# Row loads of the expert blocks issued four blocks ahead, with weight and token number copied out of the row

### Which function is being tuned?

```python
gate_scores = softmax(einsum('btd,ed->bte', x, Wg))
topk_val, topk_idx = top_k(gate_scores, 2)
topk_val = topk_val / (topk_val.sum(-1, keepdims=True) + EPS)
comb = (one_hot(topk_idx, E) * topk_val[..., None]).sum(-2)
for e in range(E):
    h = einsum('btd,hd->bth', x, W1[e]) + b1[e]
    a, b = split(h, 2, axis=-1)
    g = a * sigmoid(b)
    out = out + (einsum('bth,dh->btd', g, Wo) + bo) * comb[..., e:e + 1]
```

### Which lines change?

The load of block b + 4 stands where that of block b stood, and the first slot issues blocks 0 to 4. ACT copies the token number and weight (two values of each row) into a ring `meta` of 16 places, and DVE reads the weight from there. A row buffer is used again once ACT and POOL have read it (three semaphores), no longer once the result has been stored.

```diff
+        meta = sb("meta", [P, 16, 2])
...
-        XR, XS = 11, 4
+        XR, XS, AHEAD = 11, 4, 4
...
+        meta_set = sem("meta_set")
...
             def block_slot(m, j, steady):
-                b, jb, live, past = block_of(m, j, 0, steady)
-                if live:
-                    if past(XR):
-                        g_out_done(sp, b - XR)
-                    src = sp.value_load(tab_row[0:1, bass.ds(b, 1)], min_val=0, max_val=ROWS - BR)
-                    sp.dma_start(xrow[b % XR], routed_x[bass.ds(src, BR)]).then_inc(xrow_in[b % XR], 16)
+                at = m * 3 + j
+                for b in range(AHEAD + 1) if at == 0 else [at + AHEAD]:
+                    if b < NB:
+                        if b >= XR:
+                            sp.wait_ge(meta_set, b - XR + 1)
+                            sp.wait_ge(x_lo_done, b - XR + 1)
+                            sp.wait_ge(row_id_set, b - XR + 1)
+                        src = sp.value_load(tab_row[0:1, bass.ds(b, 1)], min_val=0, max_val=ROWS - BR)
+                        sp.dma_start(xrow[b % XR], routed_x[bass.ds(src, BR)]).then_inc(xrow_in[b % XR], 16)
...
                     act.copy(xsplit[:, b % XS, 0:D], xrow[b % XR][:, 0:D]).then_inc(x_hi_done, 1)
+                    if past(16):
+                        act.wait_ge(g_ready, b - 15)
+                    act.copy(meta[:, b % 16], xrow[b % XR][:, D:XW]).then_inc(meta_set, 1)
...
                     dve.wait_ge(lin_biased, b + 1)
+                    dve.wait_ge(meta_set, b + 1)
                     if past(4):
                         g_out_done(dve, b - 4)
-                    dve.scalar_tensor_tensor(out=grow[:, b % 4], in0=lin[:], scalar=xrow[b % XR][:, D + 1:XW], in1=sig[:, jb],
+                    dve.scalar_tensor_tensor(out=grow[:, b % 4], in0=lin[:], scalar=meta[:, b % 16, 1:2], in1=sig[:, jb],
                                              op0=ALU.mult, op1=ALU.mult).then_inc(g_ready, 1)
```

### Where does the old version spend its time?

How to read it: one execution, slowest core, us unless ns; L and a number is a source line. 1 busy time by engine, 2 the same in 40 slices (tenths; PEclk the granted TensorE clock), 3 DMA queues, 4 the chain that set the end, 5 groups by cost and what they waited for, 6 DMA issues and landing times.

```text
span 723.6 us, 11962 instructions
## 1 busy us (share of the span) xinstructions
PE 626.1 (87%) x3157; PEld 441.1 (61%) x3157; DVE 606.3 (84%) x997; ACT 260.2 (36%) x680; POOL 528.1 (73%) x457
## 2 busy tenths in 40 slices
PE   6999999989898998998976407999999989939894
PEld 5788877868786877786855203444444434418884
DVE  2799999999999899999998634998888878736994
ACT  1225352433433442434323402333333333312554
POOL 3687869898999898989894544676666666637771
PEclk9999999999999999999997557999999999978998
DMA  6220200303113112131144134776687676759962
GB/s 211 81 72 17 87 30 23 118 30 116 42 48 103 44 44 104 41 102 41 37 162 158 59 126 124 199 201 187 190 189 192 182 184 182 183 194 388 342 211 88
DMA packets 86927, 92.85 MB, mean 128 GB/s; under 512 B 45229, under 2 KB 69549, under 8 KB 85838
## 3 DMA queue, kind: packets, MB, share of 16 engines
q1 hardware_dynamic: 72958, 59.75, 28.3%
q0 software_dynamic: 8816, 27.21, 11.2%
q10 hardware_dynamic: 5088, 5.12, 2.1%
HBM read 49.50 MB, written 33.24 MB: 114 GB/s over the span
## 4 chain that ended last, share of the span: by engine, by line
issue 32%; POOL 27%; DVE 20%; PE 12%; DMA 4%; SPq 2%; ACT 1%; POOLq 1%; DVEq 0%; ACTq 0%
DVE ps_o L1091 12%; POOL sprod L844 8%; POOL routed_g L907 7%; PE ps_s L510 5%; POOL w_raw L919 3%; POOL w_lo L858 2%; POOL w_raw L897 2%; POOL routed_x L803 2%; DMA xtok<-w_raw 1%; POOL row_id L898 1%; DMA sprod<-routed_g 1%; DMA routed_g<-vprod,row_id 1%; DVE onorm L1116 1%; PE ps_t L608 1%; PE ps_kv L608 1%
## 5 line engine op out<-in xcount | busy, mean ns | idle before, releaser
L510 PE MATMUL ps_s<-sprod,eye 128*128 128x256 f32 x1024 | 232.5, 386 | 15.7 <-POOL sprod L844 13.5
L844 POOL TENSOR_TENSOR sprod<-qt,kv 128x4096 f32<-128x4096 f32 (+1 forms) x32 | 222.4, 6949 | 25.8 <-ACT kv L710 22.3
L510 PEld LDWEIGHTS ps_s<-sprod,eye 128*128 128x128 f32 x1024 | 195.3, 193 | 50.5 <-POOL sprod L844 17.1
L1091 DVE TENSOR_REDUCE ps_o<-vprod 128x256 f32<-128x4096 f32 x32 | 141.3, 4417 | 0.0
L1034 DVE TENSOR_TENSOR vprod<-ps_p,kv 128x4096 f32<-128x4096 f32 x32 | 141.3, 4415 | 0.0
L907 POOL DMA_INDIRECT routed_g<-vprod,row_id x71 | 71.1, 1002 | 28.4 <-issue 15.1
L803 POOL DMA_INDIRECT routed_x<-x,posi x60 | 60.3, 1005 | 35.6 <-POOL x L815 18.5
L682 ACT COPY ot<-ps_t 128x256 f32<-128x256 f32 x32 | 11.9, 372 | 149.8 <-PE ps_t L529 109.5
L897 POOL TENSOR_TENSOR w_raw<-kv,w_raw 128x256 bf16<-128x256 f32 x47 | 31.2, 665 | 39.9 <-ACT w_raw L749 39.8
L919 POOL TENSOR_TENSOR w_raw<-sprod 128x512 f32<-128x512 f32 x32 | 39.9, 1268 | 8.2 <-DMA sprod<-routed_g 6.7
L608 PE MATMUL ps_kv<-w_hi,xtok 128*128 x96 | 25.5, 390 | 15.6 <-DMA xtok<-w_raw 15.6
(11 more groups left out here) (228 smaller groups left out, 1203.3 us busy)
## 6 DMA issues: line engine op xcount, KB each, us to landing
sprod<-routed_g SPq DMA_DIRECT2D x32, 512.0 KB, 6.5
w_raw<-in_w_dram SPq DMA_DIRECT2D x8, 1024.0 KB, 5.3
kv<-routed_x SPq DMA_DIRECT2D x47, 129.0 KB, 2.3
xtok<-in_x_dram SPq DMA_DIRECT2D x32, 128.0 KB, 2.1
sprod<-in_b_dram SPq DMA_DIRECT2D x8, 512.0 KB, 4.9
out_dram<-vprod ACTq DMA_DIRECT2D x8, 512.0 KB, 3.0
xt<-in_xT_dram SPq DMA_DIRECT2D x31, 128.0 KB, 2.3
routed_x<-pad SPq DMA_DIRECT2D x11, 129.0 KB, 3.5
```

What stands on the lines that cost most here:

```text
L510: mm = pe.matmul(ps_s[:, 0:HG], eye[:], sprod[:, b, k], start=(k == 0), stop=(k == DH - 1))
L844: pool.tensor_tensor(sprod[:, b, d0:DH].rearrange("p d (h g) -> p d h g", h=H), qr, kr, ALU.mult).then_inc(sprod_ready, 1)
L1091: dve.tensor_reduce(osum, vprod[:], AX.X, ALU.add).then_inc(norm_step, 1)
```

### How long did it take before?

| | |
|---|---|
| median of 3 runs | 723.62 us (721.0 to 724.13) |
| profiled execution | 725.42 us, span 723.6 us |
| granted TensorE clock, mean | 0.947 |
| busy in the span: PE, DVE, ACT, POOL | 87%, 84%, 36%, 73% |
| first row load of the expert stage | at 432.12 us |
| last matmul of the expert stage ends | at about 637.7 us |
| PE busy from 500 to 541 us | 39.14 us of 41.00 |
| PE busy from 580 to 618 us | 34.11 us of 38.00 |
| PE waiting for a transposed block, 450 to 640 us | 10.3 us in 11 waits |
| DMA share, 500 to 541 us | 0.73 |

### What was predicted before the run?

The prediction took SP's queue, 2.62 us from load to load, to set the expert stage's pace. 723.6 + 7.2 (3.6 loads, 3.6 waits, copy 0) = 730.8 us, trimmed to 729.5 us, between 723 and 735.

### Faster or slower?

Slower: a run takes 0.74% more time than it did.

| | before | after |
|---|---|---|
| median, 12 runs each | 722.47 us (717.78 to 724.13) | 727.17 us (722.23 to 730.36) |
| ratio to before, 95% interval | | 1.0074 (1.0053 to 1.0094) |
| profiled execution, span | 725.42 us, 723.6 us | 730.36 us, 728.2 us |
| first row load of the expert stage | 432.12 us | 431.22 us |
| from it to the first transpose | 3.56 us | 7.09 us |

The account below looks back on a forecast made before the run.

Parts of the forecast that it names:

- Four more loads before the first transpose: Start of the expert stage: seven loads instead of three precede the first transpose, 4.5 us less 0.95 us idle, +3.6 us.
- The loads aren't made up for later: End of the expert stage: matmuls of the last seven blocks run back to back, nearly as before, so nothing is returned.
- Three waits in place of one: SP's queue before each load: one more semaphore instruction, 0.03 us plus as much gap, for 60 blocks, +3.6 us.
- Freed buffer, earlier arrival: Row loads on SP: the wait for the result stored eleven blocks earlier looks long met, so both give little.
- some rare late conversions would vanish: Conversions in the expert stage: some rare late ones disappear, taking the forecast from 730.8 to 729.5 us.
- Faster, because late rows were the loss: SP's queue: irregular delays are waits for late rows, earlier loads remove them, about 718 us; chance 0.14 of over 0.5% faster.

### Why was the prediction right, and what its terms came to?

**The main cause.** The instruction queue of SP, not the arrival of the rows, sets the pace of the expert stage, and the change puts more into that queue ahead of the transposes for which PE waits: four more row loads before the first transpose, and one more semaphore instruction a block. The kernel became 5.3 us slower by the ratio (medians 727.2 and 722.5 us). That the queue sets the pace is shown by the kernel with the whole change in which ACT's queue issued every second row load: the same transfers, buffers and waits took 711.2 us against 720.7 us before (ratio 0.986, 0.981 to 0.992), PE's waits for transposed blocks fell from 10.3 to 0.7 us and the stage went from 2.82 to 2.60 us a block, which is PE's own 2 x 1.29 us; the transposes landed no sooner (2.7 against 2.8 us in the median). A queue that is busy through and through shows no long wait in the profile: on SP the load (0.35 us) and the transpose (1.22 us) make only 1.6 of 2.7 us a block (median), and the rest is a register load of about 0.5 us, 0.16 us of address work, further short instructions and small gaps. The Trainium skill (Perfetto Trace Analysis, "What 'DMA-bound' means") lists this limit, the issuing engine's sequencer, beside that of the DMA engines, and under "DMA Optimizations" says that where it binds, balancing the transfers over the issuing engines may help. The measured 1.4% agrees with the advice.

**Four more loads before the first transpose: +3.6 us was forecast, right within the uncertainty.** The first transpose moved from 3.56 to 7.09 us behind the first row load, +3.5 us, and to 11.5 us with loads eight blocks ahead, which took 729.9 us. With the earlier loads as the only difference they cost 3.0 us where a load waits for one semaphore (ratios 1.0018 and 0.9976 to before) and 5.0 us where it waits for three (1.0074 and 1.0004), each with an uncertainty of 2 to 3 us. The loads aren't made up for later, as predicted: near the end of the stage PE runs back to back anyway, for six blocks before the change (the prediction said seven) and for 13 after it.

**Three waits in place of one: +3.6 us was forecast; between 2.0 and 4.0 us measured.** The term was one more semaphore instruction of 0.03 us and as much of a gap, 0.06 us for 60 blocks. The instruction is there, 28 ns, once a block, and the mean gap before a load is 0.04 to 0.07 us longer in the kernels with three waits than in those with one (1.05 against 0.99 us without the earlier loads, 1.05 and 1.08 against 1.01 us with them). By the timed runs the waits cost 2.0 us without the earlier loads and 4.0 us with them, so no error in this term is shown. The price doesn't carry over to more waits: six further waits on every load of the kernel before, three more instructions, cost 5.0 us, 1.7 us for each; the register load behind them became shorter, 356 instead of 498 ns, and took part of the cost back.

**Freed buffer, earlier arrival: "little", and a little taken off. The size was right, its reason was not.** The profile puts 8.8 us of SP's waits down to the stored result, but the gap before a load was as long for the first blocks (0.8 to 1.1 us), which don't wait for it, as in the mean (1.01 us). With the copy and the freed buffer alone the kernel took 720.4 us, 1.7 us less than before (0.9976, 0.9956 to 0.9995). The prediction took 1.3 us off because some rare late conversions would vanish; the conversions weren't late (next paragraph), so that the two numbers agree is luck. What gives the 1.7 us wasn't tried apart. The copy on ACT costs nothing that can be seen there.

**Faster, because late rows were the loss: no.** The prediction's rival was that the long transposes and one semaphore instruction of 0.645 us are waits for rows that came late. In the trace before the change both conversions of a block were done 2.2 us (median) before its transpose started, and 1.9 to 2.7 us before each of the four transposes that held the queue for over 2 us. The instruction of 0.645 us stands before the transpose of the last block, at 628.61 us, where no more loads fill the queue. Long transposes are in the trace after the change as in that of before. What makes them long is open.

The forecast of +5.9 us on 723.6 met +4.7 in the medians and +5.3 by the ratio. The loads and the waits were each priced at two values, so how much of this is the one and how much the other stays open.

### What carries over to other kernels?

When two transfers a block go out of one queue, add up everything that the queue does between them, register loads and address work too, and compare the sum with the busiest engine's time a block; here it was 2.7 against 2.6 us in the median, and prefetching through the same queue could only cost. If the queue is the limit, take work from it (share the issues with an idle queue: -1.4% here) before moving work forward in it. A distance that is filled before the first useful transfer costs one issue of the queue's time for each step, 1.1 us here, and isn't returned if the stage ends bound by another engine.

### What did the runs show of the hardware?

- A register load of SP from on-chip memory took 0.26 to 1.0 us, with a median of 0.50 us; with three semaphore instructions in front of it the median was 0.36 us. Instructions in front of it are so partly free. Register loads with no transpose in front of them took 0.27 us, so the longer time goes with the transpose before; what holds it isn't shown.
- With the loads on two queues the DMA engines' share rose from 0.73 to 0.84 in the same stretch, and the transposes still took 1.20 us of the queue and 2.7 us to land. The Trainium skill (DMA: Bandwidth & Descriptors, "Issuing engines are not separate DMA queues") says that issuing from several engines saves only the sequencer's time to start a transfer, usually little beside the transfer; here that time was worth 9.5 us in the medians, as the queue was the limit.
- Two traces of the same kernel differed by 0.1 us a block (2.89 and 2.79 us). Part of it is that some transposes hold the queue for more than 1.35 us, nine in the one trace and four in the other. Over the nine traces 39 transposes took more than 1.5 us, and 34 of these belong to every seventh block (9, 16, 23 and so on to 65). Their conversions were done long before in the traces looked at (1.9 us and more for those over 2 us before the change); the cause is open.
